# Moving four early loads behind the encoders' last stores but one, and one weight sum ahead of the weighing, in a fused recommendation tower

### What is the reference?

```python
def enc(W1, b1, g, be, W2, b2):
    h = gelu(_ln(x @ W1.T + b1, g, be))          # 2048 -> 2048
    return (h @ W2.T + b2).reshape(Bsz, N, D)    # -> 4 fields of 512
sr, si = enc(er...), enc(ei...)
# complex attention over the 4 fields, 8 heads: q, k, v from sr and si
ar = qr @ kr + qi @ ki; ai = qi @ kr - qr @ ki
w = softmax(sqrt(ar**2 + ai**2 + 1e-8) * HD**-0.5)
attn_r, attn_i = (w @ vr) @ Wo_r.T + bo_r, (w @ vi) @ Wo_i.T + bo_i
# one complex product for each field n, with its own weights
R = attn_r @ int_Wr[n].T - attn_i @ int_Wi[n].T
I = attn_r @ int_Wi[n].T + attn_i @ int_Wr[n].T
phase = arctan2(Ii * Rj - Ri * Ij, Ri * Rj + Ii * Ij)
f = cos(phase) * strength[..., None]
sup_r = einsum('bijd,bjd->bd', f, R); sup_i = einsum('bijd,bjd->bd', f, I)
# normalise, measure with Mr and Mi, layer norm, gelu; then three top layers with r_x beside it
h = relu(concat([z, r_x]) @ W_top1 + b_top1); h = relu(h @ W_top2 + b_top2); y = h @ W_top3
```

### What does the change do?

Three waits and one call move. In the encoders, SyncE issues `ids` ahead of the four `w_qk` loads 2 to 5, and these four now wait until each slot's stores but the last have landed. In the attention, the wait for all stores moves from ahead of the `w_v` loads to ahead of the first load of tile 1. In turn 1 of the blend, VectorE makes the second field's weight sum ahead of `pair_weights` and `superpose`, in place of behind them.

```diff
@@ encode, sync, behind the last unit's weights
                             if q < 2:
                                 sp.dma_start(att["w_qk"][:, 1 - q, :], dram["wqkv"][0, 1 - q])\
                                   .then_inc(loaded["w_qk"][1 - q], 16)
+                        sp.dma_start(common["ids"][:, :, :], dram["ids"]).then_inc(loaded["ids"], 16)
+                        for slot in range(2):
+
+                            sp.wait_ge(stored[slot], 16 * (STORES - 1))
                         for h in range(2, EARLY_QK):
                             sp.dma_start(att["w_qk"][:, h, :], dram["wqkv"][h // 2, h % 2])\
                               .then_inc(loaded["w_qk"][h], 16)
-                        sp.dma_start(common["ids"][:, :, :], dram["ids"]).then_inc(loaded["ids"], 16)
@@ mix, sync
             for h in range(EARLY_QK, 2 * DT):
                 sp.dma_start(w_qk[:, h, :], dram["wqkv"][h // 2, h % 2]).then_inc(qk_loaded[h], 16)
-            for z in range(2):
-                sp.wait_ge(ends["stored"][z], 16 * STORES)
             for h in range(4):
                 sp.dma_start(w_v[:, h, :], dram["wqkv"][DT + h // 2, h % 2]).then_inc(v_loaded[h], 16)
             for t in range(NT):
@@
                         store_wo(h)
                         if h < 2:
                             load_wo(h + 2)
+                if t == 0:
+                    for z in range(2):
+                        sp.wait_ge(ends["stored"][z], 16 * STORES)
                 if t + 1 < NT:
                     load_s(t + 1, 0)
@@ mix, vector
                     weight_sum(i, 0)
                 if i == 1:
+                    weight_sum(i, 1)
                     pair_weights(i - 1, 0)
                 if over:
                     superpose(i - 1, 0)
@@
-                if inter:
+                if inter and i != 1:
                     weight_sum(i, 1)
```

### What does the profiler show before the change?

One profiled execution on the slowest core, in us unless ns is written; L12 is line 12 of the kernel. 1 busy time (PEld: TensorE's weight loads), 2 busy tenths in 40 slices (PEclk: granted clock), 3 DMA queues, 4 the chain that ended last, 5 costly groups with the idle time before them and its releaser, 6 DMA issues.

```text
span 2982.7 us, 33457 instructions
## 1 busy us (share of the span) xinstructions
PE 2890.9 (97%) x11760; PEld 2183.7 (73%) x11760; DVE 1843.1 (62%) x2575; ACT 1152.1 (39%) x1774; POOL 96.2 (3%) x65
## 2 busy tenths in 40 slices
PE   8999999999999999999989999999999999999985
PEld 7878878888888888877868888888875455555542
DVE  5455633355533554443426777787777898888894
ACT  4334423244323443244335555545542232233322
POOL 0000000000000000000030000000001100000000
PEclk9999999999999999999999999999999999999998
DMA  4222235532344224437883322222258656666541
GB/s 170 95 74 99 98 118 153 175 117 89 116 148 141 99 95 123 148 113 237 284 331 121 109 72 89 105 101 97 95 210 327 238 230 249 257 260 248 226 179 39
DMA packets 159745, 467.85 MB, mean 157 GB/s; under 512 B 11296, under 2 KB 76960, under 8 KB 118048
## 3 DMA queue, kind: packets, MB, share of 16 engines
q1 hardware_dynamic: 89888, 430.84, 39.9%
q10 hardware_dynamic: 68736, 35.66, 4.0%
q0 software_dynamic: 1024, 0.07, 0.1%
HBM read 380.54 MB, written 85.99 MB: 156 GB/s over the span
## 4 chain that ended last, share of the span: by engine, by line
PE 86%; DVE 5%; DMA 4%; ACT 3%; issue 1%; SPq 0%; ACTq 0%; DVEq 0%
PE bank L651 44%; PE bank L1588 16%; PE bank L1519 10%; PE bank L1535 6%; PE bank L1610 5%; PE bank L1548 4%; DMA w_raw<-w2r 2%; ACT k_st L920 1%; DMA s<-stage 1%; PE bank L1562 1%; DVE w_lo L508 1%; PE bank L1490 1%; DVE rstd L536 0%; ACT w_hi L379 0%; DMA raw<-x 0%
## 5 line engine op out<-in xcount | busy, mean ns | idle before, releaser
L508 DVE TENSOR_TENSOR w_lo<-w_raw,w_hi 128x512 fp32r<-128x512 f32 x544 | 371.3, 690 | 751.4 <-ACT w_hi L379 750.5
L379 ACT CAST w_hi<-w_raw 128x512 fp32r<-128x512 f32 x544 | 331.4, 617 | 426.4 <-PE bank L651 226.8
L651 PE MATMUL bank<-x_hi,w_hi 128*128 128x512 f32 x1024 | 402.0, 393 | 12.8 <-DVE w_lo L508 12.6
L651 PE MATMUL bank<-h_hi,w_hi 128*128 128x512 f32 x1024 | 402.8, 393 | 6.3 <-ACT stage L450 3.7
L651 PE MATMUL bank<-x_hi,w_lo 128*128 128x512 f32 x1024 | 400.6, 391 | 0.0
L651 PE MATMUL bank<-x_lo,w_hi 128*128 128x512 f32 x1024 | 400.5, 391 | 0.0
L651 PE MATMUL bank<-h_hi,w_lo 128*128 128x512 f32 x1024 | 399.0, 390 | 0.0
L651 PE MATMUL bank<-h_lo,w_hi 128*128 128x512 f32 x1024 | 399.0, 390 | 0.0
L1519 PE MATMUL bank<-s_in,w_qk 128*128 128x512 f32 x1536 | 371.3, 397 | 12.4 <-DVE stage L592 12.4
L1519 PEld LDWEIGHTS bank<-s_in,w_qk 128*128 128x128 f32 x1536 | 287.8, 189 | 71.7 <-DVE stage L592 12.8
L651 PEld LDWEIGHTS bank<-x_hi,w_hi 128*128 128x128 f32 x1024 | 193.6, 189 | 54.7 <-issue 8.8
(11 more groups left out here) (157 smaller groups left out, 3511.3 us busy)
## 6 DMA issues: line engine op xcount, KB each, us to landing
ring_f<-wf SPq DMA_DIRECT2D x96, 1024.0 KB, 7.3
w_raw<-w1i SPq DMA_DIRECT2D x32, 1024.0 KB, 4.9
w_raw<-w2r SPq DMA_DIRECT2D x32, 1024.0 KB, 5.6
s<-stage ACTq DMA_DIRECT2D x128, 256.0 KB, 4.5
w_raw<-w2i SPq DMA_DIRECT2D x32, 1024.0 KB, 6.0
s_in<-s SPq DMA_DIRECT2D x32, 1024.0 KB, 7.6
o<-o_stage SPq DMA_DIRECT2D x64, 512.0 KB, 2.9
ring_r<-o SPq DMA_DIRECT2D x32, 1024.0 KB, 7.8
```

The source lines that it names most:

```text
L379: act.copy(w_hi[:, q, :], w_raw[:, slot, q * QC:(q + 1) * QC]).then_inc(wh_ready, 1)
L508: dve.tensor_tensor(w_lo[:, q, :], w_raw[:, slot, q * QC:(q + 1) * QC], w_hi[:, q, :], ALU.subtract).then_inc(wl_ready, 1)
L651: mm = pe.matmul(out, a_, b_, start=(kt == 0 and k == 0), stop=(kt == KT - 1 and k == 2))
```

### How long did it take before?

| | |
|---|---|
| time, median of 3 | 2983.9 us (2983.79 to 2983.97) |
| profiled execution | 2984.51 us, span 2982.7 us |
| TensorE busy | 2890.9 us (97%) |
| VectorE, ScalarE busy | 1843.1 us (62%), 1152.1 us (39%) |
| mean granted clock | 0.989 |
| granted clock in 1536 to 1540, in 2330 to 2334 | 0.50, 0.50 |
| DMA, mean | 157 GB/s |
| DMA in 1504 to 1532 (seven stretches of 4 us) | 393 to 431 GB/s |

### What was predicted before the run?

TensorE, busy for 97% of the span, was taken to set the pace, so only its gaps could be won: 15.1 us at the handover + 4.2 us in the blend = 19.3 us, giving 2964.6 us, range 2961.5 to 2972.

### Did it help?

Run time stayed within half a per cent, down by 0.26%.

The changed kernel takes 2976.4 us (median of 8, 2972.91 to 2979.34) against 2983.9 us (median of 8): a ratio of 0.9974, 95% interval [0.9964, 0.9985], so 7.6 us less, where 19.3 were forecast. The profiled execution took 2973.53 us, span 2971.7 us; TensorE was busy for 2890.4 us (97%) at a mean granted clock of 0.989.

What follows compares the result with a forecast made beforehand.

Steps and rivals of the forecast that it cites:

- The four loads held back free the encoders' last store but one: Handover from encoders to attention: store lands in about 5 us, by 1526; 12.4 + 2.75 = 15.1 us won.
- The delayed loads arrive in time, so nothing is taken back at the handover: Handover: first of four w_qk loads wanted about 11 us after 1528; a load takes 2.6 us at some 400 GB/s.
- its case of a slower kernel: Handover: delayed loads, six more behind them, come some 25 us late for the second projections; 2990 us; chance of slower 0.02.
- The second field's weight sum made ahead is worth 4.2 us: Turn 1 of the blend: eight matmuls run 4.7 us earlier at full clock; 4.2 us left after a later wait.
- a wait of some 3 us ahead of that product: Turn 1 of the blend: the next product waits some 3 us for parts that VectorE finishes at 2330.1, unmoved.
- The wait of 0.5 us foreseen for the superposed sum: End of turn 1 of the blend: TensorE waits some 0.5 us for sup, ready at 2354.6 as before.
- The strongest case for slower: Handover: delayed w_qk loads come some 25 us late for the second group of projections; 2990 us; chance of slower 0.02.

### Why was the prediction wrong?

The forecast was 2964.6 us (2961.5 to 2972), the measurement 2976.4 us, against 2983.9 us before: 7.6 us gained in place of 19.3. The direction and both places were right; one step failed, since it left out who else uses the queue, and one term was too large.

**Main cause.** The early `w_v` loads took back 9.5 of the some 15.5 us won at the handover (the stretch from the first attention matmul to the second batch tile, called tile 1). The change also moves the wait for the encoders' last stores from ahead of the four 1 MB `w_v` loads to behind them, so that they are issued at 1527.9 in place of 1546.7. The first 1 MB store of the split output weights, issued at 1541.5, then landed after 18.56 us. The loads that reuse its buffer came late, ScalarE stood still 3.3 and 3.5 us in its evacuations for them, and TensorE idled 7.71 us (0.94 before) and ran 16 matmuls in 6.42 us (3.72 before): 6.8 + 2.7 = 9.5 us. The 6.0 us left there and 2.85 us in the blend make 8.9 us between the two profiled executions; the medians moved by 7.6, with 4.5 to 10.7 us as the 95% interval. With the `w_v` loads alone moved behind the first two store-and-load round trips, the store landed in 8.2 us, the wait was 0.93 us, the stretch from the first attention matmul to tile 1 fell from 89.9 to 80.4 us, and the kernel took 2967.6 us. With the load of ids alone put back, so that the gathers start later, the store still took 18.65 us and the time was 2975.9 us.

**The four loads held back free the encoders' last store but one, worth 15.1 us: right.** That store landed in 2.42 us in place of 16.73; the 12.39 us idle gap and the slow 48 matmuls are gone. With only this wait taken out again, TensorE idled 15.25 us there and the kernel took 2983.9 us. Where nothing was taken back, in the kernel with `w_v` moved behind, the handover was 95.9 - 80.4 = 15.5 us shorter. One reading in this step was off: the forecast let the store land in about 5 us, by 1526, but in the profile before it starts at 1524.98, so 5 us end at 1530. The next matmul stood 1.6 us behind the landing there, and TensorE had work until 1530.95; by these rows (an estimate) some 0.7 us of waiting would have been left. That none was left is owed to a store faster than forecast. Its start did not help: it started 3.1 us ahead of the first attention matmul, as before (3.0).

**The delayed loads arrive in time, so nothing is taken back at the handover: the step that failed.** It held for the `w_qk` loads, the only ones that it checked: TensorE ran its first three groups of projections without a wait for any. But it asked only what the consumers of those loads need. The forecast counted the six loads behind them only in its case of a slower kernel, as a danger to the projections. It put nothing down for what is issued next into the same queue: stores and loads of the output weights that must go out and come back, one after the other, within 30 us. Ten loads of 1 MB and two of 0.5 MB, at the 400 GB/s that the forecast itself used, are some 28 us of work from 1523.6 on, which puts the end at 1552. A store issued at 1541.5 behind them could not land in the 4.8 us that the same store had taken before; it took 18.56.

**The second field's weight sum made ahead is worth 4.2 us: right in kind, too large.** Turn 1 of the blend was 2.85 us shorter in the profile; with the sum alone put back the kernel took 2979.3 us, 2.9 more, and turn 1 was 2.5 us longer. The forecast had the product behind the one that needs the sum start 4.7 us sooner; it started 51.37 - 46.75 = 4.62 us sooner, counted from the turn's first matmul. It also had a wait of some 3 us ahead of that product; it was 3.41 us. The term that failed is the clock: the forecast let that product run at full clock behind its wait, and its eight matmuls took 5.37 us in place of 3.60. The changed kernel's windows (columns: stretch, length, busy us of TensorE and its weight load, VectorE, ScalarE, GpSimd, then granted clock, DMA share, GB/s) show the half clock come in behind the wait:

```profile
2316.00:2320.00 4.00, 0.94 (x3) 0.11 (x1) 3.90 (x6) 0.00 (x0) 0.00 (x0) 1.00 1.01 422
2320.00:2322.00 2.00, 1.65 (x3) 0.70 (x4) 2.00 (x2) 0.00 (x0) 0.00 (x0) 0.66 1.01 426
2322.00:2324.00 2.00, 2.00 (x4) 0.95 (x3) 2.00 (x3) 0.00 (x0) 0.00 (x0) 0.50 0.32 135
```

4.62 - 1.77 = 2.85 us is what was left. Of this, 0.24 us comes from a wait of 0.35 us for a load of the blend, which stands in the profile before and neither in the changed kernel's nor in that with the sum put back; so the sum itself gave 2.5 to 2.6 us by the profiles. The wait of 0.5 us foreseen for the superposed sum did not appear. TensorE came there some 1.8 us later than forecast, which would account for it.

**The strongest case for slower did not come:** no `w_qk` load was late.

### What carries over to other kernels?

A wait that keeps loads back is often also what keeps the queue empty for something small and urgent behind them. Before moving it, list everything issued to the DMA engines in the next 30 us, add up the bytes at the measured rate, and look for chains of store, wait and load within that time: the first link behind the backlog pays for it (18.56 us here, the links behind it 4.7 and 6.8 us), and all others start that much later. A gain at one wait is booked only when the next place where the same engines meet has been priced too. A wait of TensorE that is left, or moved, is priced with the half clock that can come behind it: here 1.77 us behind a wait of 3.41 us.

### What did the runs show of the hardware?

A 1 MB store behind a backlog of loads issued from the same engine took 18.56 us to land, and 18.65 us with the load of ids put back; it took 8.2 us without the four loads last in that backlog, and 4.8 us before the change. The Trainium skill, "DMA: Bandwidth & Descriptors", section "Queues, rings and completion order", says that on each DMA engine the descriptors of a queue are consumed in ring order; the 10 us that the removal of four 1 MB loads ahead saved at some 400 GB/s agree with that.

A store on another queue was slowed too: stores of 256 KB on ScalarE's queue took 16.73 and 19.30 us with SyncE's loads in flight, and 2.42 us with these held back. The same section of the Trainium skill says that an engine goes round between its queues packet by packet; these stores go out in small packets beside large ones (in 1490 to 1560 of the kernel before, 4369 packets for 2.16 MB on that queue and 4883 for 21.30 MB on SyncE's), and the runs do not tell how much that is of their delay.

TensorE's clock fell to 1.2 GHz (granted 0.50) after a wait of 3.41 us, in the midst of work already resumed: the granted clock was still 1.00 in 2316 to 2320 and 0.50 in 2322 to 2324, while TensorE was busy, since 2320.35. It cost 1.77 us there and 2.7 us behind the wait of 7.71 us. The Trainium skill, "TensorE: Matmul & The Clock Gate", section "Part 1: The HAM clock gate", describes a block that watches how busy TensorE has been and passes half of the clock pulses after idleness; the trace agrees.
